# Adding gated expert rows onto the shared rows in DRAM, tile by tile

### What does this kernel compute?

```
logits = x @ w_router.T; probs = softmax(logits); vals, idx = top_k(probs, 2)
acc = gelu(x @ Ws1.T + bs1) @ Ws2.T + bs2              # shared expert, every token
y_e = gelu(x @ W1[e].T + b1[e]) @ W2[e].T + b2[e]      # 8 experts, each token goes to 2
out = SCALE * (acc + gate1 * y_e1 + gate2 * y_e2)      # D = 1024, D_FF = 4096
```

### What does the change do?

Every slot of the sorted rows gets a token number and a gate: GpSimd scatters (token, gate) pairs of 8 bytes to `row_d` beside each scatter of rows, and one DMA loads them back by slot. Unused slots point at 256 spare rows behind the tokens. A routed tile's PSUM is multiplied by its rows' gates on the way to `yst`, and two indirect DMAs with an add put its rows onto the shared rows in `acc_d`; they are issued from GpSimd behind the next tile's weight gathers. The end loads one sum per token by a plain DMA, and has seven sets of four buffers.

```diff
-NCB = 3
+NCB = 7
+NSLOT = ND * G // 128
...
+    acc_d = nc.dram_tensor("acc_d", [T + G, D], F32, kind="Internal").ap()
+    row_d = nc.dram_tensor("row_d", [ND * G, 2], F32, kind="Internal").ap()
...
+            E.wait_ge(S["d_row"].h, S["d_row"].at(NT - 1))
+            load(row_t.ap(), row_d.rearrange("(j p) c -> p j c", p=128), "d_rt", "all")
             for ti, (kind, k) in enumerate(TILES):
-                if ti:
+                if ti and kind == "S":
                     stores(ti)
...
                 if i < NT:
                     c_ = cb[i % NCB]
-                    load(c_[2].ap(), ysh_d[i * 128:(i + 1) * 128, :], f"d_cl{i % NCB}")
-                    load(c_[3].ap(), da["x"][i * 128:(i + 1) * 128, :], f"d_cl{i % NCB}")
+                    if i == EARLY_CB:
+                        E.wait_ge(S["t_y"].h, S["t_y"].at(len(TILES) - 1, 1, 1))
+                    load(c_[1].ap(), da["x"][i * 128:(i + 1) * 128, :], f"d_cl{i % NCB}")
                     if i >= NCB:
                         E.wait_ge(S[f"d_out{i % NCB}"].h, S[f"d_out{i % NCB}"].at(i - NCB))
-                    load(c_[4].ap(), s_scr[i * 128:(i + 1) * 128, :], f"d_cl{i % NCB}", i)
+                    load(c_[2].ap(), s_scr[i * 128:(i + 1) * 128, :], f"d_cl{i % NCB}", i)
...
+                    E.indirect_dma_start(out=row_d[:, :], out_offset=rows(row_d, u32(idx_s[s_])[:, i:i + 1]),
+                                         in_=row_s[s_][:, i, :], in_offset=None).then_inc(
+                        S["d_row"].h, S["d_row"].tick(i, by=16))
...
+            def add_rows(ti):
+                k = TILES[ti][1]
+                if k == 0:
+                    E.wait_ge(S["v_row"].h, S["v_row"].at("idx"))
+                for th in range(2):
+                    sem = S[f"d_a{th}" if k else f"d_y{th}"]
+                    E.wait_ge(sem.h, sem.at(ti - 1))
+                for th in range(2):
+                    E.wait_ge(S["v_y"].h, S["v_y"].at(ti, th, 1))
+                    E.indirect_dma_start(out=acc_d[:, :],
+                                         out_offset=rows(acc_d, u32(idx_t)[:, 2 * k + th:2 * k + th + 1]),
+                                         in_=yst[th].ap(), in_offset=None, compute_op=ALU.add).then_inc(
+                        S[f"d_a{th}"].h, S[f"d_a{th}"].tick(ti, by=16))
...
+                if k:
+                    add_rows(ti - 1)
             last = len(TILES) - 1
+            add_rows(last)
             for th in range(2):
-                E.wait_ge(S[f"d_y{th}"].h, S[f"d_y{th}"].at(last))
+                E.wait_ge(S[f"d_a{th}"].h, S[f"d_a{th}"].at(last))
             for i in range(NT):
...
-                for s_ in range(2):
-                    E.indirect_dma_start(out=c_[s_].ap(), out_offset=None, in_=ys_d,
-                                         in_offset=rows(ys_d, u32(idx_s[s_])[:, i:i + 1])).then_inc(
-                        S[f"d_cg{i % NCB}"].h, S[f"d_cg{i % NCB}"].tick(i, by=16))
+                load(cb[i % NCB][0].ap(), acc_d[i * 128:(i + 1) * 128, :], f"d_cg{i % NCB}", i)
...
+                            ins = E.tensor_scalar(out, bank(2 + th, dh), row_t[:, 2 * k + th, 1:2], None, ALU.mult)
...
-                E.scalar_tensor_tensor(ysh, y1, m1[:, i:i + 1], ysh, ALU.mult, ALU.add).then_inc(*fin("y1"))
-                E.scalar_tensor_tensor(ysh, y2, m2[:, i:i + 1], ysh, ALU.mult, ALU.add).then_inc(*fin("acc"))
-                E.scalar_tensor_tensor(y1, y1, 1.0, ysh, ALU.add, ALU.mult).then_inc(*fin("silu"))
+                E.scalar_tensor_tensor(t_, t_, 1.0, acc, ALU.add, ALU.mult).then_inc(*fin("silu"))
```

More of the change, by code:

```diff
@@ L195, in host_prep @@
     g["b1d"] = b1.reshape(NE, 32, 128).transpose(0, 2, 1)
+    none = np.zeros((ND * G, 2), np.float32)
+    none[:, 0] = T + np.arange(ND * G) % G
+    g["none"] = none
     g["tri"] = np.triu(np.ones((128, 128)), 1)
@@ L215 @@
     ("w_routert", (D, 8)), ("b2ext", (NE, D)),
-    ("wall", (NE, NQ, 128, 8192)), ("b1d", (NE, 128, 32)), ("tri", (128, 128)), ("cst", (128, 96)),
+    ("wall", (NE, NQ, 128, 8192)), ("b1d", (NE, 128, 32)), ("none", (ND * G, 2)), ("tri", (128, 128)), ("cst", (128, 96)),
 ]
@@ L226 @@
     "d_s0", "d_s1", "d_xb0", "d_xb1", "d_xb2", "d_xb3",
-    "d_fill", "d_ffnc", "d_cst", "t_lg", "v_rt", "a_rt", "t_rank", "t_gT", "v_gT", "d_xk0", "d_xk1", "d_sc0", "d_sc1",
+    "d_fill", "d_none", "d_row", "d_a0", "d_a1", "v_row", "d_rt", "d_ffnc", "d_cst", "t_lg", "v_rt", "a_rt", "t_rank", "t_gT", "v_gT", "d_xk0", "d_xk1", "d_sc0", "d_sc1",
     "d_w0", "d_w1", "d_w2", "d_w3", "d_w4", "d_w5", "d_w6", "d_w7", "d_b1s", "d_b10", "d_b11",
     "d_xg", "t_xT", "v_xT", "t_h", "a_h", "t_y", "t_w", "v_y", "d_y0", "d_y1",
-    "d_cg0", "d_cg1", "d_cg2", "d_cl0", "d_cl1", "d_cl2", "v_fin", "a_fin", "d_out0", "d_out1", "d_out2",
+    "d_cg0", "d_cg1", "d_cg2", "d_cg3", "d_cg4", "d_cg5", "d_cg6",
+    "d_cl0", "d_cl1", "d_cl2", "d_cl3", "d_cl4", "d_cl5", "d_cl6",
+    "v_fin", "a_fin", "d_out0", "d_out1", "d_out2", "d_out3", "d_out4", "d_out5", "d_out6",
     "ph_t", "ph_v", "ph_a",
@@ L242, in build @@
     xs_d = nc.dram_tensor("xs_d", [ND * G, D], BF16, kind="Internal").ap()
-    ys_d = nc.dram_tensor("ys_d", [ND * G, D], F32, kind="Internal").ap()
-    ysh_d = nc.dram_tensor("ysh_d", [T, D], F32, kind="Internal").ap()
+    acc_d = nc.dram_tensor("acc_d", [T + G, D], F32, kind="Internal").ap()
+    row_d = nc.dram_tensor("row_d", [ND * G, 2], F32, kind="Internal").ap()
     with ExitStack() as st:
@@ L330, in build @@
         gatesT = A.alloc(T)
+        row_s = [A.alloc32(NT, 2) for _ in range(2)]
+        row_t = A.alloc32(NSLOT, 2)
+        idx_t = A.alloc32(NSLOT)
         A.free(xTd, xg, *yst)
@@ L344, in build @@
         A.free(*ring)
-        cb = [[A.alloc32(D) for _ in range(5)] for _ in range(NCB)]
+        cb = [[A.alloc32(D) for _ in range(4)] for _ in range(NCB)]
+        EARLY_CB = sum(c[-1].off + c[-1].n <= ring[4].off for c in cb)
         EARLY = 0
@@ L372, in sync_program @@
             load(cst.ap(), da["cst"][:, :], "d_cst", "all")
+            load(row_d, da["none"], "d_none", "all")
             for i in range(NT + 3):
@@ L400, in stores @@
                     E.wait_ge(S["v_y"].h, S["v_y"].at(ti, th, 1))
-                    load((ysh_d if kind == "S" else ys_d)[k * G + th * 128:k * G + (th + 1) * 128, :], yst[th].ap(),
-                         f"d_y{th}", ti)
+                    load(acc_d[k * G + th * 128:k * G + (th + 1) * 128, :], yst[th].ap(), f"d_y{th}", ti)
             E.wait_ge(S["v_rt"].h, S["v_rt"].at("idx"))
@@ L429, in sync_program @@
                     E.wait_ge(S["v_fin"].h, S["v_fin"].at(j, "out"))
-                    load(out_ap[j * 128:(j + 1) * 128, :], cb[j % NCB][4].ap(), f"d_out{j % NCB}", j)
+                    load(out_ap[j * 128:(j + 1) * 128, :], cb[j % NCB][2].ap(), f"d_out{j % NCB}", j)
                 if i < NT:
                     c_ = cb[i % NCB]
-                    load(c_[2].ap(), ysh_d[i * 128:(i + 1) * 128, :], f"d_cl{i % NCB}")
-                    load(c_[3].ap(), da["x"][i * 128:(i + 1) * 128, :], f"d_cl{i % NCB}")
+                    if i == EARLY_CB:
+                        E.wait_ge(S["t_y"].h, S["t_y"].at(len(TILES) - 1, 1, 1))
+                    load(c_[1].ap(), da["x"][i * 128:(i + 1) * 128, :], f"d_cl{i % NCB}")
                     if i >= NCB:
                         E.wait_ge(S[f"d_out{i % NCB}"].h, S[f"d_out{i % NCB}"].at(i - NCB))
-                    load(c_[4].ap(), s_scr[i * 128:(i + 1) * 128, :], f"d_cl{i % NCB}", i)
+                    load(c_[2].ap(), s_scr[i * 128:(i + 1) * 128, :], f"d_cl{i % NCB}", i)
             for j in range(NT - NCB, NT):
@@ L490, in gpsimd_program @@
             E.wait_ge(S["d_fill"].h, S["d_fill"].at("all"))
+            E.wait_ge(S["d_none"].h, S["d_none"].at("all"))
+            E.wait_ge(S["v_row"].h, S["v_row"].at("src"))
             for i in range(NT):
@@ L515, in gpsimd_program @@
                             S[f"d_w{q}"].h, S[f"d_w{q}"].tick(ti, by=16))
+                if k:
+                    add_rows(ti - 1)
             last = len(TILES) - 1
+            add_rows(last)
             for th in range(2):
-                E.wait_ge(S[f"d_y{th}"].h, S[f"d_y{th}"].at(last))
+                E.wait_ge(S[f"d_a{th}"].h, S[f"d_a{th}"].at(last))
             for i in range(NT):
-                c_ = cb[i % NCB]
                 if i >= NCB:
                     E.wait_ge(S["v_fin"].h, S["v_fin"].at(i - NCB, "out"))
-                for s_ in range(2):
-                    E.indirect_dma_start(out=c_[s_].ap(), out_offset=None, in_=ys_d,
-                                         in_offset=rows(ys_d, u32(idx_s[s_])[:, i:i + 1])).then_inc(
-                        S[f"d_cg{i % NCB}"].h, S[f"d_cg{i % NCB}"].tick(i, by=16))
+                load(cb[i % NCB][0].ap(), acc_d[i * 128:(i + 1) * 128, :], f"d_cg{i % NCB}", i)
         def tensor_program(E):
@@ L1084, in vector_program @@
```

(40 more changed lines are left out.)

### What did one profiled run look like?

How to read it: one execution, slowest core, us unless ns; L and a number is a source line. 1 busy time by engine, 2 the same in 40 slices (tenths; PEclk the granted TensorE clock), 3 DMA queues, 4 the chain that set the end, 5 groups by cost and what they waited for, 6 DMA issues and landing times.

```text
span 2673.6 us, 39927 instructions; the slowest of 8 cores (2635.4 to 2673.6 us)
## 1 busy us (share of the span) xinstructions
PE 2255.5 (84%) x15362; PEld 1454.2 (54%) x15362; DVE 628.1 (23%) x1083; ACT 742.3 (28%) x1505; POOL 833.5 (31%) x850
## 2 busy tenths in 40 slices
PE   2699999858999999999998989999999999999400
PEld 1455555544666665666665656656666666666200
DVE  3578888721000000000000000000000000000266
ACT  5365566521222222111121222212211122222011
POOL 1000000001300002555554545545555555553121
PEclk9899999978999999999999999999999999999755
DMA  8900910097400004937799982964917987110598
GB/s 204 145 17 17 162 61 17 30 168 168 156 17 16 17 17 78 181 59 140 161 156 158 162 150 40 179 107 75 222 29 135 166 167 158 25 25 17 168 323 278
DMA packets 159366, 305.45 MB, mean 114 GB/s; under 512 B 82550, under 2 KB 85286, under 8 KB 157968
## 3 DMA queue, kind: packets, MB, share of 16 engines
q0 software_dynamic: 124176, 187.34, 40.7%
q1 hardware_dynamic: 35008, 115.56, 13.9%
HBM read 905.54 MB, written 73.92 MB: 366 GB/s over the span
## 4 chain that ended last, share of the span: by engine, by line
PE 77%; DMA 11%; issue 5%; DVE 4%; ACT 2%; another core or an unknown queue 0%; SPq 0%; POOL 0%; DVEq 0%; ACTq 0%; PEldq 0%; POOLq 0%
PE ps L782 31%; PE ps L757 31%; DMA out<-arena 4%; DMA arena<-wall,arena 4%; PE ps L629 3%; PE ps L698 3%; PE ps L533 2%; DMA arena<-x 1%; PE ps L579 1%; PE ps L653 1%; PE ps L564 1%; PE ps L566 1%; PE ps L739 1%; DMA s_scr<-arena 1%; DMA arena<-s_scr 1%
## 5 line engine op out<-in xcount | busy, mean ns | idle before, releaser
L512 POOL DMA_INDIRECT arena<-wall,arena x736 | 730.0, 992 | 974.6 <-PEq L763 551.9
L757 PE MATMUL ps<-arena 128*128 128x256 bf16 x7936 | 889.4, 273 | 78.3 <-PE ps L757 52.2
L782 PE MATMUL ps<-arena 128*128 128x512 bf16 x3968 | 887.8, 384 | 26.5 <-PE ps L757 13.7
L757 PEld LDWEIGHTS ps<-arena 128*128 128x128 bf16 x7936 | 769.1, 98 | 204.6 <-issue 115.6
L1331 ACT ACTIVATE arena<-ps,arena 128x256 bf16<-128x256 f32 x992 | 413.6, 471 | 1471.9 <-PE ps L757 1425.3
L782 PEld LDWEIGHTS ps<-arena 128*128 128x128 bf16 x3968 | 388.4, 99 | 507.5 <-issue 65.9
L1104 DVE COPY arena<-ps 128x512 f32<-128x512 f32 x124 | 77.0, 684 | 906.6 <-PE ps L782 848.9
L1094 DVE COPY arena<-ps 128x1024 bf16<-128x1024 bf16 x46 | 29.7, 686 | 861.5 <-PE ps L739 861.4
L444 POOL DMA_DIRECT2D arena<-wall x8 | 4.3, 547 | 517.4 <-PE ps L629 463.2
L629 PE MATMUL ps<-arena 128*128 128x512 bf16 x512 | 117.2, 379 | 1.4 <-DVE arena L868 1.1
L859 DVE TENSOR_TENSOR arena<-ps,arena 128x512 bf16<-128x512 f32 x160 | 104.7, 684 | 32.4 <-PE ps L579 30.9
(11 more groups left out here) (163 smaller groups left out, 1157.0 us busy)
## 6 DMA issues: line engine op xcount, KB each, us to landing
ys_d<-arena SPq DMA_DIRECT2D x46, 512.0 KB
arena<-x SPq DMA_DIRECT2D x32, 512.0 KB, 10.7
arena<-wall POOLq DMA_DIRECT2D x8, 2048.0 KB
arena<-xs_d SPq DMA_DIRECT2D x23, 512.0 KB
arena<-wall,arena POOLq DMA_INDIRECT x736
s_scr<-arena SPq DMA_DIRECT2D x16, 512.0 KB, 3.3
ysh_d<-arena SPq DMA_DIRECT2D x16, 512.0 KB
arena<-ysh_d SPq DMA_DIRECT2D x16, 512.0 KB, 9.3
```

Source lines behind the costliest of these rows:

```text
L512: E.indirect_dma_start(out=ring[q][:, a * 2048:(a + 1) * 2048], out_offset=None, in_=wrows, in_offset=rows(wrows, u32(idx_w)[:, k, q * NA ...
L757: ins = E.matmul(hbank(u)[:, f % 2 * G:f % 2 * G + G], w_[:, fi, c, :], rhs, start=(c == 0), stop=(c == NC_ - 1))
L782: ins = E.matmul(out, Hb[:, f, th * 128:(th + 1) * 128], w_[:, fi, dh * 512:(dh + 1) * 512], start=(f == 0 and kind == "D"), stop=(f == 31))
```

### What were the times without the change?

| | |
|---|---|
| time, median of 3 runs | 2681.92 us (2662.97 to 2784.19) |
| profiled execution: its time, and the span of its slowest core | 2675.17 us, 2673.6 us |
| TensorE busy | 2255.5 us (84%) |
| VectorE, ScalarE, GpSimd busy | 23%, 28%, 31% |
| DMA, mean over the span | 114 GB/s |
| chain that ended last | TensorE 77%, DMA 11%, issue 5%, VectorE 4% |

### What happened to the run time?

The edit cost 2.0% of the run time.

The changed kernel took 2766.64 us (median of 4 runs, 2721.6 to 2910.49) against 2676.36 us before (2662.97 to 2784.19). It is 1.0203, with a 95% interval of 1.0135 to 1.027: slower, though not surely by 2%.

The account below looks back on a forecast made before the run. The prediction took the kernel's end to be bound by DMA, with TensorE idle there. From 2681.9 us it took 65 us for the tail and added 6 us for the routed tiles: 2623 us, range 2597 to 2662.

Parts of the forecast that it names:

- The tail: At the kernel's end, bound by DMA: four blocks per 128 tokens instead of six, about 105 us, 65 us less.
- The routed tiles: Adds replace plain stores, reading 1 MB more per tile; 6 us charged where a new expert's weights fill DMA.
- the slack: In the routed tiles, the waits of the adds were said to have a whole tile to spare.
- The slower case: Adds hold their queue 10 us each, delaying seven new experts' weights: 140 us, about 2757 us; slower overall given 0.07.

### Why was the prediction wrong?

I forecast 2623 us, 2% faster; the kernel took 2766.64 us against 2676.36 (medians), 2721.6 us in its shortest execution, and was slower: the ratio given with the result is 1.0203 (1.0135 to 1.027). The main cause is that the two adds per routed tile lengthen the row of DMAs that GpSimd issues at a tile's start from five to seven, and that on the cores of one die (the late die) the signals of TensorE come later by some 1.46 us for each DMA added to such a row. On core 3, the slowest, TensorE waits for its own signal at the first weight slot's end of a tile and stops there for 4.23 us, and its 23 routed tiles took 1521.2 us in place of 1426.6. Of these 94.6 us, some 65 are this stop (92.0 us in all in place of 27.2), and 36 are slower matmuls: at the end of each of the 21 stops of about 4 us the granted clock fell to 0.50, 1.2 GHz, for 3.4 to 6.8 us; other idle time fell by some 7 us. With plain stores in the adds' place all cores took 1408 to 1418 us. With two scatters of 8-byte rows beside these stores, the late die took 1511 to 1533 us again and the kernel 2741 us or more.

- **The tail** was right, in part by luck. I forecast 105 us in place of 170; it took 96 to 107 us. The rate stayed at 329 GB/s and fewer bytes moved, as the forecast had it. But the two last adds took 13.2 us where I had put 6, and blocks moved beside them (259 GB/s from 2626.6 to 2640 us) that the sum had put behind. VectorE did not set the pace, though on core 3 the chain runs through it from 2645.8 to 2663.6 us.
- **The routed tiles** are the step that failed. I gave them a term of 6 us, for the adds' bytes beside the weights of a new expert, said of the adds' own waits that they "have a whole tile of slack", and put the adds' issue on GpSimd at nothing. Core 7 bears the slack out: it lost nothing at the boundary. But the issue delayed signals that have nothing to do with the adds, and on core 3 the routed tiles cost 94.6 us more. On the four cores of the other die they cost 13 to 46 us more, so 6 us was too little there too; TensorE's waits for weights on core 4 grew from 5.7 to 37.8 us.
- **The routing of the pairs** had no term at all. Its 32 more scatters of 8-byte rows fall into the shared tiles, and core 3 took 520.8 us for them in place of 491.6. With the adds left out and the pairs kept, one die took 510 to 531 us for the shared tiles and the other 499 to 504 us. No run left the pairs out, so that they are the cause is read from the trace, where ScalarE and TensorE wait for late signals while GpSimd issues them, and not shown by a run.
- **The slower case** that I named, about 2757 us, came near in its time by luck: it had each add hold the weights' queue for 10 us. Writing the rows without the add, or 8 bytes in place of each 4 KB row, left TensorE's stop at 3.7 to 4.2 us, so neither bytes nor reading made it.
- **What the trace before had shown.** On core 2, with five DMAs in a row (four gathers and the bias gather), ScalarE's third and fourth bank of a tile ran together after an idle 2.75 us, and TensorE's first boundary took 0.94 us in place of 0.48:

```profile
1103.51 1.57 ACT L1331 ACTIVATE arena<-ps,arena 128x256 bf16<-128x256 f32 x4 [2.75 <-PE ps L757]
...
1104.05 4.20 PE L757 MATMUL ps<-arena 128*128 128x256 bf16 x37 [0.94 <-PE ps L757]
```

On cores 0 to 3 this boundary took 0.9 to 1.4 us in nearly all routed tiles, on cores 4 to 7 it took 0.48 us in all. So one die had no slack left for a longer row; GpSimd's busy share of 31% doesn't show it.

The sum for the slowest core: 3.2 us later start, 29.2 us in the shared tiles, 94.6 us in the routed ones, 73.3 us less tail, 53.7 us in all: 2720.0 against 2666.3.

That the matmuls' starts on the late cores look regular while their signals are late fits the Trainium skill, "Perfetto Trace Analysis", section "Per-engine timelines": a matmul's reported end is an estimate, and its signal is pushed when PSUM has acknowledged the write and then has to spread. The page gives no time for it; in the trace of the changed kernel the signal of a tile's third PSUM bank on core 3 comes 4.2 us after the start of the matmul that sends it (1320.22 to 1324.39), on core 7 0.29 us.

What stays open: why the cores of one die have this and those of the other don't, and what in GpSimd's issue holds the signals (the writing of descriptors, their fetching, or the signals that the DMAs send themselves, 16 from each whatever its bytes). The recording of the trace itself isn't ruled out either: of the 17152 signals that the DMAs of the changed kernel send on a core, the trace holds 9363 to 10983 on cores 0 to 3 and 17038 to 17109 on cores 4 to 7, and in every profile, that of the kernel before too, it is the late die that has so few. Taking out TensorE's wait for its own signal removed the gap at the first boundary, but two cores of the late die still took 1495 and 1540 us for the routed tiles, against 1387 to 1409 us on the other die. So this wait is one place where the lateness bites, not the only one; on one of these cores even matmuls that neither wait nor signal came 0.9 us apart. How much of the 13 to 46 us on the other die is the adds' reading at the destination stays open: with the rows written without the add that die took 1408 to 1426 us for the routed tiles, with the adds 1419 to 1451.

### What carries over to other kernels?

Cost an added DMA on GpSimd's queue by its place in a row of issues, and not only by its bytes and its own wait: look at what the other engines signal each other meanwhile, on each core, not only on the slowest. A wait of an engine for its own last signal, written only to pass that signal on, exposed the lateness here (4.2 us at a tile's first boundary); letting the receiver wait for the original signal took that stop away, though not all of the loss. And a saving that every core makes is not the kernel's if the same change costs more on a few cores, since the slowest sets the time.

### What did the runs show of the hardware?

- In a row of DMAs issued by GpSimd, signals from TensorE to ScalarE and to itself came late on one die's cores: 1.33, 4.22 and 7.17 us of gap for five, seven and nine DMAs, in the experiments' profiles. The other die's cores issued the same rows with 0.48 us at the same boundary, but for a few tiles with nine DMAs (up to 6.21 us). In the profiles of the two kernels it was cores 0 to 3, in those of the experiments cores 4 to 7. In the changed kernel cores 1 and 3 stopped for about 4.1 us with seven DMAs, cores 0 and 2 for about 2.4 us.
- An indirect DMA with an add took GpSimd 1.6 us to issue, without the add 1.0 us. At the end two adds of 0.5 MB landed in 13.2 us beside other loads, the plain store before in 3.06 us.
- At the end of each of the 21 stops of about 4 us in core 3's routed tiles TensorE's granted clock fell to 0.50 for 3.4 to 6.8 us. On core 2, whose stops were mostly 2.4 us, it did so 7 times in the 23 tiles, on core 7, without such stops, 3 times.
- With TensorE's own wait removed, TensorE on one core started single matmuls 0.89 us apart for some microseconds, with nothing in the program to wait for and no signal to send (1385.40 and 1386.29 us).
